# Two VectorE operations change places in the step of a DLRM tower: scaling the gathered rows, and the bias of the projected vectors

**Profile.** One profiled execution on the slowest core, in us unless ns is written; L12 is line 12 of the kernel. 1 busy time (PEld: TensorE's weight loads), 2 busy tenths in 40 slices (PEclk: granted clock), 3 DMA queues, 4 the chain that ended last, 5 costly groups with the idle time before them and its releaser, 6 DMA issues.

```text
span 610.3 us, 11621 instructions
## 1 busy us (share of the span) xinstructions
PE 536.7 (88%) x4327; PEld 379.7 (62%) x4327; DVE 432.5 (71%) x806; ACT 344.4 (56%) x731; POOL 398.7 (65%) x426
## 2 busy tenths in 40 slices
PE   1547878889899989999999999999999999999998
PEld 0425655556566666766666676767667666756677
DVE  3489885969767876779676886779667886688410
ACT  1135555646657655556656665566656675576423
POOL 5777775777767775677767776677767776670200
PEclk9988897989899998999999999999999999999999
DMA  6911121211112131111212121111212121211000
GB/s 203 372 38 25 27 49 25 46 33 38 41 25 52 27 71 20 38 40 38 59 23 53 28 69 27 45 33 44 54 26 49 28 54 25 49 27 30 23 3 1
DMA packets 28032, 29.89 MB, mean 49 GB/s; under 512 B 9848, under 2 KB 20382, under 8 KB 27592
## 3 DMA queue, kind: packets, MB, share of 16 engines
q0 software_dynamic: 13504, 13.85, 11.9%
q1 hardware_dynamic: 14456, 15.29, 7.9%
q10 hardware_dynamic: 16, 0.01, 0.0%
HBM read 23.01 MB, written 0.01 MB: 38 GB/s over the span
## 4 chain that ended last, share of the span: by engine, by line
PE 53%; SPq 12%; DVE 10%; ACT 10%; issue 6%; DMA 5%; POOL 3%; ACTq 0%; POOLq 0%
SPq L364 12%; PE bank_h L451 11%; PE bank_m L474 9%; PE bank_u L414 9%; ACT sq L674 5%; PE bank_g L399 4%; PE bank_y L425 4%; PE bank_t L439 4%; PE bank_t L390 4%; DMA zs<-zbig 3%; PE bank_u L439 3%; POOL emb L315 2%; ACT zt L744 2%; DVE tt L972 2%; DVE var L948 2%
## 5 line engine op out<-in xcount | busy, mean ns | idle before, releaser
L315 POOL DMA_INDIRECT emb<-in_tables,ids x416 | 395.1, 950 | 153.3 <-issue 110.9
L674 ACT ACTIVATE sq<-tt 128x512 f32<-128x512 f32 x128 | 130.3, 1124 | 34.7 <-DVE tt L972 34.7
L941 DVE TENSOR_TENSOR prod<-bank_g,emb 128x512 f32<-128x512 f32 (+1 forms) x64 | 37.8, 590 | 110.4 <-PE bank_g L399 107.4
L451 PE MATMUL bank_h<-wz,zr 128*128 128x512 f32 x192 | 97.3, 634 | 19.7 <-ACT zt L744 16.5
L414 PE MATMUL bank_u<-mix_w,emb 128*128 128x192 f32 (+4 forms) x512 | 86.6, 314 | 8.6 <-DVE emb L960 8.5
L414 PEld LDWEIGHTS bank_u<-mix_w,emb 128*128 128x128 f32 x512 | 80.2, 199 | 11.6 <-DVE emb L960 9.0
L972 DVE TENSOR_TENSOR tt<-bank_y,biasc 128x512 f32<-128x512 f32 x128 | 82.0, 682 | 2.2 <-PE bank_y L425 2.2
L988 DVE TENSOR_TENSOR tt<-tt,bank_z 128x1024 f32<-128x1024 f32 x64 | 78.1, 1220 | 2.2
L979 DVE TENSOR_REDUCE ssum<-sq 128x32 f32<-128x1024 f32 x64 | 77.5, 1211 | 1.9 <-ACT sq L674 1.9
L451 PEld LDWEIGHTS bank_h<-wz,zr 128*128 128x128 f32 x192 | 35.1, 196 | 69.0 <-issue 64.2
L425 PE MATMUL bank_y<-us,proj 64*128 64x512 f32 x256 | 72.7, 645 | 0.7 <-ACT us L666 0.7
(11 more groups left out here) (123 smaller groups left out, 639.6 us busy)
## 6 DMA issues: line engine op xcount, KB each, us to landing
emb<-in_tables,ids POOLq DMA_INDIRECT x416, 2.4
zs<-zbig SPq DMA_DIRECT2D x62, 40.5 KB
zs<-zbig SPq DMA_DIRECT2D x62, 36.0 KB
dense<-in_dense SPq DMA_DIRECT2D x8, 256.0 KB, 5.3
wfull<-in_wfull SPq DMA_DIRECT2D x1, 2048.0 KB, 10.9
wz<-in_wrows SPq DMA_DIRECT2D x1, 1536.0 KB, 14.0
w<-in_w SPq DMA_DIRECT2D x1, 1280.0 KB, 14.0
zs<-zbig SPq DMA_DIRECT2D x62, 16.5 KB
```

What stands on the lines that cost most here:

```text
L315: pool.indirect_dma_start(emb[:, e, t, D * a:D * a + D], None, x_in["tables"], bass.IndirectOffsetOnAxis(ap=ids[:, col:col + 1], axis=0),) ...
L451: mm = pe.matmul(bank_h[:, :], zr[:, s, :], wz[:, s, :], start=(s == 0), stop=(s == SLOTS - 1))
L674: A(sq[:, GRP * a:GRP * a + GRP, :].rearrange("p (q w) v -> p q v w", w=WIDE), tt[:, u % 2, q0:q0 + n, C0:ZC, :], ACT.Square).then_inc(sq_ ...
```

**Timings so far.**

- time, median of 3 runs: 607.76 us (606.62 to 610.31)
- profiled execution, its own time: 612.12 us
- its span: 610.3 us
- mean granted TensorE clock: 0.975 of full speed
- TensorE busy: 536.7 us (88%)
- VectorE busy: 432.5 us (71%)
- ScalarE busy: 344.4 us (56%)
- GpSimd busy: 398.7 us (65%)
- the bias, L972: 128 operations, 82.0 us

**Task.**

```python
y = layer_norm(jnp.einsum('bnd,ed->bne', sparse_t, Ws), gs, bs)   # 64 -> 128, 26 rows
y = jnp.einsum('bne,pn->bep', y, Wsi)                              # 26 rows -> 32 vectors
y = layer_norm(y, gsi, bsi)
T = jnp.concatenate([x[:, None, :], jnp.swapaxes(y, 1, 2)], axis=1)
Z = jnp.einsum('bnd,bmd->bnm', T, T)
out = layer_norm(Z[:, TRIL_I, TRIL_J] @ Wl.T, gl, bl)
# then, with the dense input, an MLP of 512, 256 and 1
```

**Patch.** In VectorE's loop over the steps, `scale_e` of chunk s-1 stands ahead of `add_bias` of chunk s-2. Both functions stay as they are, and so do the other engines' queues.

```diff
                 if i is not None:
                     norm_x(i)
+                if se:
+                    scale_e(*se)
                 if pj:
                     add_bias(*pj)
-                if se:
-                    scale_e(*se)
```

**Forecast.** The prediction took TensorE to bound most of the kernel (53% of the chain), with the bias on the path too. It summed 607.8 + 21 + 3 = 632 us, range 619 to 643 us.

**After the run.** The edit cost 4.8% of the run time.

| | before | after |
|---|---|---|
| time, median of 10 runs | 608.11 us (606.24 to 610.99) | 637.64 us (636.88 to 639.23) |
| ratio, 95% interval | | 1.0484 (1.0464 to 1.0504) |
| span of the profiled execution | 610.3 us | 635.4 us |
| mean granted TensorE clock | 0.975 | 0.973 |

A forecast was written before the change was run, and what follows sets the result against it.

The forecast's parts named there:

- Direction and mechanism: VectorE's scaling, which nothing on the chain awaits, delays the bias, then squares, ScalarE's product copies and transposes or SyncE moves; slower.
- The delay of one bias, 1.05 us from the rows: VectorE must first wait for the root, then do reciprocal and scaling, so the bias starts some 1.05 us later.
- Steps with the MLP hide it: In steps with the top MLP, ScalarE idles 1.77 us before the copy, and the delay disappears there.
- 20 chunks on the path, each counted in full, 21 us: The path crosses the bias in about 20 of 64 chunks; each pays the full 1.05 us, 21 us in all.
- 3 us for chunks in which the root comes late or that come onto the path only now: Chunks where ScalarE reaches the root late, or that newly join the chain, add an estimated 3 us.
- The way of no loss: near ties, or moves that take up the delay: Crossings nearly tie with TensorE's queue, or SyncE moves absorb the delay; time stays at 609 us; chance within 1% 0.10.

**Why the kernel became slower, and where the prediction was off.**

The main cause: with the scaling ahead of it, the bias of the projected vectors starts about 1.05 us later in its step (1.08 us in one light step, that is one without a piece of the MLP and with a root that comes in time: 1.25 us after the step's first product before, 2.33 us now). The bias releases ScalarE's squares, the squares stand in ScalarE's queue ahead of the copies of the products, and TensorE's next transposes wait for these copies: 15.8 us before, 45.2 us after. In steps in which ScalarE comes late to the root of the variance, VectorE now waits for it ahead of the bias (22.5 us in all, 4.8 us before), and in two such steps the bias is 1.9 and 2.4 us late. The time went from 608.11 to 637.64 us. Two runs show the link. With the scaling put between the two halves of the bias, so that the first squares start in time while VectorE does the same work, the kernel took 613.8 us, beside 606.4 us for the kernel before. With ScalarE's copies moved ahead of its squares, the same change of VectorE's order cost 4.05 us (642.64 to 646.69) in place of 29.5. That VectorE's later operations are late as well accounts for 7 us at most: with VectorE only waiting for the root ahead of the bias, they are as late as after the change, and the kernel took 613.65 us.

That an engine's order can cost so much rests on its queue: ScalarE's copy, whose operands had been there since TensorE's products (ended at 365.22 us in the light step after the change), started only behind the squares (at 366.49 us). The Trainium skill, PSUM — Partial Sum Buffer, section "Engine vs sequencer instructions", says that the queues of ScalarE, VectorE and GpSimd are strictly first in, first out; the traces agree (ScalarE idles 1.46 us ahead of the squares of a light step, and the copy still comes after them).

Point by point:

- **Direction and mechanism.** The prediction said that the scaling is waited for by nothing, that the bias is on the path, and that the delay runs through the squares and the copies to the transposes or the moves. This held, with two small exceptions in the first steps: the scaling was on the chain of the kernel before in two chunks (1.2 us), below the lines that the page prints, and TensorE's mixing did wait for scaled rows, 8.5 us before and 6.9 us after. So the sooner rows gave back a little there.
- **The delay of one bias, 1.05 us from the rows.** Right for a step with a piece of the MLP's first layer (1.05 us) and for a light step (1.08 us). Too small where ScalarE comes late to the root: 1.9 and 2.4 us in two of every eight steps of the regular stretch (the steps from about 295 us on in the trace before, where the pattern of eight lengths recurs).
- **Steps with the MLP hide it.** Right for the MLP's first and second layer: in the regular stretch four of eight steps kept their length to 0.01 us.
- **20 chunks on the path, each counted in full, 21 us.** The count was right for the kernel before: the whole chain passes through the bias of 20 chunks. The way to it had some luck: the chain holds 13.6 us of the bias, about 0.68 us for each chunk, where the prediction divided a share rounded to 2%, 12.2 us, by the 0.60 us of one chunk. "In full" was too much: the steps of these 20 chunks together grew by 16.5 us, 0.83 us each. In the regular stretch the two such steps of every eight grew by 0.59 and 0.93 us. In the first, VectorE already has the dense input's normalisation between clip and bias, so the root is ready and only reciprocal and multiplication are added. In the second, TensorE's own queue covers the last 0.14 us.
- **3 us for chunks in which the root comes late or that come onto the path only now.** This is the term that was mis-sized; the trace has 11.9 us for it. The path passes through the bias of 37 chunks after the change, 17 more. In the regular stretch the two new ones of every eight steps grew by 0.79 and 0.75 us, as much together (1.54 us) as the two old ones (1.52 us). Half of the loss there comes from steps that the chain of the kernel before did not show. They are steps in which ScalarE comes late to the root: the prediction named them, but put no row beside its 3 us. Over the whole trace the steps of the 17 new chunks grew by 11.9 us together and the other 26 shrank by 3.0 us; with the 16.5 us above that is 25.4 us. The errors partly cancelled, so 632 us came within 6 us of 637.64 us.
- **The way of no loss: near ties, or moves that take up the delay.** It did not come about as a whole, but parts of it are in the trace. Two steps that stood still for the moves of SyncE's queue before (12.64 and 11.47 us) are 4.2 and 3.2 us shorter now, while steps around them grew, and SyncE's share of the chain fell from 12% to 7%.

How the cost divides: with VectorE only waiting for the root ahead of the bias, the kernel was 1.2% slower; with wait and reciprocal ahead, 1.8%; with the multiplication too, 4.8%. The first two numbers have intervals that overlap (0.8 to 1.6% and 1.3 to 2.3%). The jump of the last part goes with the number of chunks whose bias is on the path: 20, 23, 26 and 37. One step with a late root shows how: in the kernel before and in these three, in this order, ScalarE's copies start 4.46, 5.11, 5.23 and 5.96 us after the step's first product, and TensorE's transposes 5.81, 5.81, 5.83 and 6.53 us. The first delays use up the slack of such a step (the time by which its copies can be late at no cost), and the multiplication then counts there too, with 0.70 us.

**What to carry to other kernels.**

Before two operations of one engine change places, ask of each who waits for it and what stands behind that waiter in its own queue: here the delay of an addition was paid by copies that do not read it. Count the steps that are on the path, but compare the delay with the slack of the others too; the share of the chain counts only the first, and a delay as long as the slack brings the others onto it. An operation that waits for another engine brings that wait along: where ScalarE was late with the root, what stood behind the scaling was 1.9 and 2.4 us late in the regular stretch, not 1.05. If two operations must be so ordered, splitting the one that is waited for, and doing its first half in time, keeps most of the time (613.8 in place of 637.6 us).

**What the runs showed that was not expected.**

The cost did not grow evenly with the delay: wait and reciprocal, about half of the 1.05 us, cost 1.8%, the multiplication, the other half, 3.0%. And moving ScalarE's copies ahead of its squares made VectorE's order nearly free, but cost 36 us by itself (606.42 to 642.64 us). By the list of waits, TensorE's Gram products then wait 43.7 us for ScalarE's copy of the transposed rows, which stands behind the squares in its turn; without that edit it is 0.7 us.
